# Step sizes of a selective scan made in three groups, half of the gate moved, two table uses moved

**Profile.** One profiled execution on the slowest core, in us unless ns is written; L12 is line 12 of the kernel. 1 busy time (PEld: TensorE's weight loads), 2 busy tenths in 40 slices (PEclk: granted clock), 3 DMA queues, 4 the chain that ended last, 5 costly groups with the idle time before them and its releaser, 6 DMA issues. The chain is left out here.

```text
span 631.6 us, 10822 instructions
## 1 busy us (share of the span) xinstructions
PE 521.9 (83%) x2664; PEld 401.0 (63%) x2664; DVE 449.8 (71%) x1393; ACT 363.8 (58%) x991; POOL 283.9 (45%) x289
## 2 busy tenths in 40 slices
PE   7876597886799999999989999999813999999600
PEld 5531264454577887778877789998712887888400
DVE  4556998587879789697684676567540788888658
ACT  2869784664878787795655856656410544555200
POOL 1413644434666555755126317207643455565500
PEclk9876789988999999999999999999965999999855
DMA  7221666765531133200892009602295358997395
GB/s 254 75 71 54 169 172 212 190 204 171 165 108 40 62 101 101 101 2 2 238 295 83 29 16 329 199 1 85 95 290 186 117 154 271 292 280 209 108 393 204
DMA packets 88602, 96.74 MB, mean 153 GB/s; under 512 B 7234, under 2 KB 80602, under 8 KB 87530
## 3 DMA queue, kind: packets, MB, share of 16 engines
q1 hardware_dynamic: 77498, 75.66, 39.3%
q0 software_dynamic: 6144, 17.34, 7.5%
q10 hardware_dynamic: 4912, 3.17, 1.8%
HBM read 60.20 MB, written 35.78 MB: 152 GB/s over the span
## 5 line engine op out<-in xcount | busy, mean ns | idle before, releaser
L958 PE MATMUL ps<-big 128*128 128x256 f32 (+6 forms) x1864 | 435.2, 374 | 36.9 <-DVE ps L1469 15.7
L958 PEld LDWEIGHTS ps<-big 128*128 128x128 f32 (+2 forms) x1864 | 300.5, 182 | 124.2 <-DVE ps L1469 31.0
L598 POOL TENSOR_TENSOR big<-big 128x512 f32<-128x512 f32 x64 | 86.8, 1356 | 129.4 <-DVE big L1478 105.4
L633 POOL DMA_INDIRECT dispatched<-big x64 | 62.3, 973 | 75.5 <-DVE big L1687 41.4
L662 POOL DMA_INDIRECT expert_out<-big x64 | 61.3, 958 | 56.6 <-issue 39.6
L848 ACT ACTIVATE big<-big 128x256 f32<-128x256 f32 x128 | 57.9, 502 | 45.1 <-DVE big L1600 45.0
L1589 DVE CUSTOM_DVE_ANT_0 big<-ps,big 128x256 f32<-128x256 f32 x128 | 49.2, 420 | 32.6 <-PE ps L958 31.6
L837 ACT ACTIVATE big<-big 128x256 f32<-128x256 f32 x128 | 63.4, 498 | 2.0 <-DVE big L1589 1.3
L755 ACT ACTIVATE big<-big 128x255 f32<-128x255 f32 x128 | 56.9, 498 | 1.7 <-issue 0.8
L938 ACT ACTIVATE big<-ps 128x256 f32<-128x256 f32 x64 | 24.5, 383 | 41.2 <-PE ps L1331 40.9
L1595 DVE COPY big<-ps 128x512 f32<-128x512 f32 x64 | 43.8, 684 | 2.2 <-PE ps L1201 2.2
(11 more groups left out here) (204 smaller groups left out, 644.1 us busy)
## 6 DMA issues: line engine op xcount, KB each, us to landing
dispatched<-initrec SPq DMA_DIRECT2D x8, 1092.0 KB, 8.8
big<-dispatched SPq DMA_DIRECT2D x32, 273.0 KB
big<-state_rows SPq DMA_DIRECT2D x16, 512.0 KB, 5.4
expert_out<-zeros SPq DMA_DIRECT2D x8, 1024.0 KB, 7.9
big<-in_L_ffn_w_gate SPq DMA_DIRECT2D x32, 256.0 KB
big<-in_L_ffn_w_up SPq DMA_DIRECT2D x32, 256.0 KB
big<-in_L_ffn_w_down SPq DMA_DIRECT2D x32, 256.0 KB
big<-expert_out SPq DMA_DIRECT2D x3, 2048.0 KB, 14.0
```

Of the source, the lines that this page charges most:

```text
L598: pool.tensor_tensor(place, hst[s % 2], c_row(s), ALU.mult).then_inc(prod_done, 1)
L633: pool.indirect_dma_start(xg_dram, bass.IndirectOffsetOnAxis(loc[:, (2 * b + h) % 4, i:i + 1], 0), rec[:, (2 * b + h) % 4, :], None).then_ ...
L958: mm = lambda o, a, b, s, e, **k: pe.matmul(o, a, b, start=s, stop=e, **k)
```

**Timings so far.**

| what | value |
|---|---|
| time, median of three | 632.28 us |
| profiled execution, its own time | 633.35 us |
| its span | 631.6 us |
| busy, whole span | PE 83%, DVE 71%, ACT 58%, POOL 45% |
| 26 to 45 us (steps 0 to 5) | PE 14.56, DVE 12.35, ACT 15.95 us busy |
| 45 to 75 us (steps 6 to 11) | PE 20.05, DVE 21.74, ACT 23.78 us busy, TensorE clock 0.62 |
| 91 to 151 us (steps 17 to 33) | PE 47.76, DVE 43.21, ACT 33.42 us busy, clock 0.94 |
| 151 to 240 us (attention begins) | PE 83.66, DVE 76.07, ACT 66.89 us busy, clock 1.00 |
| 240 to 400 us | PE 156.19, DVE 116.26, ACT 108.20 us busy, clock 1.00 |
| group 1 on ScalarE | Abs 1.99, Exp 1.48, Identity 1.48 us, one after the other |
| ScalarE in step 22, before its copy at 110.77 us | idle 3.14 us |

**Computes.**

```python
def _L0_xattn(hidden_states, z, ...):
    x = silu(causal_conv(in_proj(hidden_states), conv_w) + conv_b)   # u in the kernel
    dt_low, Bm, Cm = split(x_proj(x), [8, 24])
    dt = softplus(dt_proj(dt_low) + dt_proj_b)
    A = -jnp.exp(A_log)
    def step(state, inp):
        d, b, c, u = inp
        dA = jnp.exp(d[..., None] * A)
        state = state * dA + (d * u)[..., None] * b[:, None, :]
        return state, jnp.einsum('bdn,bn->bd', state, c)
    y = scan(step) + D * x
    return y * silu(z)

x = x + tanh(g_xattn[0]) * _L0_xattn(ctx, layernorm(x), ...)
x = x + tanh(g_ffn[0])   * ternary_mlp(layernorm(x))
x = x + tanh(g_xattn[1]) * masked_cross_attention(layernorm(x), ctx)   # 16 heads, 8 kv heads
x = x + tanh(g_ffn[1])   * moe(layernorm(x))                           # 64 experts, top 8
```

**Patch.**

- Group 1 becomes sequence 1 alone (256 columns), and a new group 2 holds sequences 2 and 3 (512 columns). TensorE makes the products of both in step 3. Group 2 takes Abs and Relu on ScalarE in step 9, Exp and Identity in step 18, the rounding term on VectorE in step 19, Ln on ScalarE in step 21 with a table load on each side, and the last three VectorE pieces in steps 22, 23 and 24. It waits in buffers of its own: `late_z` behind half of the gate, `late_l` in the memory of `xT`, its rounding term in the unused part of `dtu`.
- The gate is made in two halves: four tiles in step 0, four in step 33 with a table load on each side.
- Ahead of step 0, `aexp` is made before `middle(0)`, and the table of Ln is loaded by hand as soon as ScalarE has finished with Exp of group 0.
- The small sums of step 9 go to PSUM bank 0 and wait for group 1 to be read out; the turn of w2 waits for group 2.

```diff
@@ -37,6 +37,7 @@
 CH = 4
+GATE = 2 * NST + 1
 PAIRED = 2 * NST
@@ -182,12 +183,16 @@
         u = v2(uz(ND * T), ND)
+        zs_from = uz.at()
         zs = v2(uz(NT * DM), NT)
+        late_z = v2(carver(zs_from + NT // 2 * DM, U_END)(ND * 2 * L), ND)
...
         ctxT = v2(mi(NB * PADL), NB)
+        xt_from = mi.at()
         xT = [v2(mi(ND * L), ND) for _ in range(2)]
+        late_l = v2(carver(xt_from, mi.at())(ND * 2 * L), ND)
         maskb = v2(mi(NB * L), NB)
@@ -341,9 +346,21 @@
-        def dt_place(g, e, i):
-
-            return bank(5)[:, e * L:(e + 1) * L] if g == 0 else conv_place(1, e, i)
+
+
+        STEPS = ((0, L), (L, 2 * L), (2 * L, T))
+
+        def dt_place(g, e):
+
+            return (bank(5)[:, e * L:(e + 1) * L], bank(7 * e)[:, 0:L], bank(1 + e))[g]
+
+        def step_part(full, late, g):
+
+            return full[:, :, STEPS[g][0]:STEPS[g][1]] if g < 2 else late
+
+        z_of = lambda g: step_part(sp_z, late_z, g)
+        l_of = lambda g: step_part(sp_l, late_l, g)
+        d_of = lambda g: step_part(sp_d, dtu[:, :, 2 * L:], g)
@@ -700,32 +717,28 @@
                 for e in range(ND):
-                    for i, (lo, hi) in enumerate(SPLIT[g]):
-                        ins = act.activation(sp_z[:, e, lo:hi], dt_place(g, e, i), ACT.Abs, bias=dtb[:, e:e + 1])
+                    ins = act.activation(z_of(g)[:, e], dt_place(g, e), ACT.Abs, bias=dtb[:, e:e + 1])
                 ins.then_inc(abs_done, 1)
...
             def step_relu(g):
+                lo, hi = STEPS[g]
                 act.wait_ge(dt_ps, g + 1)
                 for e in range(ND):
-                    for i, (lo, hi) in enumerate(SPLIT[g]):
-                        ins = act.activation(dt[:, e, lo:hi], dt_place(g, e, i), ACT.Relu, bias=dtb[:, e:e + 1])
+                    ins = act.activation(dt[:, e, lo:hi], dt_place(g, e), ACT.Relu, bias=dtb[:, e:e + 1])
                 ins.then_inc(relu1_done, 1)
...
             def step_exp(g):
-                lo, hi = GROUP[g]
                 act.wait_ge(abs_done, g + 1)
-                act.activation(sp_z[:, :, lo:hi], sp_z[:, :, lo:hi], ACT.Exp, scale=-1.0).then_inc(exp1_done, 1)
+                act.activation(z_of(g), z_of(g), ACT.Exp, scale=-1.0).then_inc(exp1_done, 1)
...
             def step_one(g):
-                lo, hi = GROUP[g]
                 act.wait_ge(exp1_done, g + 1)
-                act.activation(sp_l[:, :, lo:hi], sp_z[:, :, lo:hi], ACT.Identity, bias=1.0).then_inc(one_done, 1)
+                act.activation(l_of(g), z_of(g), ACT.Identity, bias=1.0).then_inc(one_done, 1)
...
             def step_ln(g):
-                lo, hi = GROUP[g]
                 act.wait_ge(exp1_done, g + 1)
                 act.wait_ge(round_done, g + 1)
-                act.activation(sp_l[:, :, lo:hi], sp_z[:, :, lo:hi], ACT.Ln, bias=1.0).then_inc(ln_done, 1)
+                act.activation(l_of(g), z_of(g), ACT.Ln, bias=1.0).then_inc(ln_done, 1)
@@ -735,11 +748,12 @@
             act.activation(tg[:, :], gates[:, :], ACT.Tanh).then_inc(tanh_done, 1)
+            act.activation(aexp, alog, ACT.Exp).then_inc(a_exp, 1)
             middle(0)
...
             step_one(0)
-            act.activation(aexp, alog, ACT.Exp).then_inc(a_exp, 1)
+            act.preload_act_table(ACT.Ln)
             step_ln(0)
@@ -749,7 +763,7 @@
                 if n == 0:
-                    act.wait_ge(dt_done, 1 if b == 0 else 2)
+                    act.wait_ge(dt_done, min(b, 2) + 1)
                 wait(act, scan_done, s - 3)
@@ -760,9 +774,9 @@
-            def gate():
+            def gate(tiles):
                 act.wait_ge(ln1_nb, 1)
-                for t in range(NT):
+                for t in tiles:
                     act.activation(zs[:, t], xres[:, t, :], ACT.Silu, bias=nb1[:, t:t + 1],
@@ -891,7 +905,7 @@
                     conv_silu(1)
-                    gate()
+                    gate(range(NT // 2))
                     act.preload_act_table(ACT.Exp)
@@ -907,6 +921,9 @@
                     weight_abs(k - 7)
+                elif k == 9:
+                    step_abs(2)
+                    step_relu(2)
                 elif k in (10, 11):
@@ -922,6 +939,16 @@
                             load_heads(act, j + 2)
+                if k == 18:
+                    step_exp(2)
+                    step_one(2)
+                elif k == 21:
+                    step_ln(2)
+                    act.preload_act_table(ACT.Exp)
+                elif k == GATE:
+                    act.preload_act_table(ACT.Silu)
+                    gate(range(NT // 2, NT))
+                    act.preload_act_table(ACT.Exp)
                 for h, at in tail_at(k, 1):
@@ -1008,10 +1035,10 @@
             def step_size(g):
+                lo, hi = STEPS[g]
                 pe.wait_ge(xdbl_sb, 2 if g == 0 else 6)
                 for e in range(ND):
-                    for i, (lo, hi) in enumerate(SPLIT[g]):
-                        ins = mm(dt_place(g, e, i), dtpT[0:RANK, e * P:(e + 1) * P], xdbl[0:RANK, lo:hi], True, True)
+                    ins = mm(dt_place(g, e), dtpT[0:RANK, e * P:(e + 1) * P], xdbl[0:RANK, lo:hi], True, True)
                 ins.then_inc(dt_ps, 1)
@@ -1060,8 +1087,8 @@
                 pe.wait_ge(ternary_done, 1)
-                pe.wait_ge(abs_done, 2)
-                pe.wait_ge(relu1_done, 2)
+                pe.wait_ge(abs_done, 3)
+                pe.wait_ge(relu1_done, 3)
                 pe.wait_ge(consts, 8)
@@ -1297,12 +1324,15 @@
                     step_size(1)
+                    step_size(2)
                 elif k == 9:
...
                     pe.wait_ge(consts, 7)
+                    pe.wait_ge(abs_done, 2)
+                    pe.wait_ge(relu1_done, 2)
                     for c in range(ND):
-                        mm(bank(2)[:, NE:2 * NE], ones[:, :], gateT[:, c], c == 0, c == 1)
-                    mm(bank(2)[:, 0:2], ones[:, :], wsc[:, 0:2], True, True, skip_group_check=True).then_inc(wsum_ps, 1)
+                        mm(bank(0)[:, NE:2 * NE], ones[:, :], gateT[:, c], c == 0, c == 1)
+                    mm(bank(0)[:, 0:2], ones[:, :], wsc[:, 0:2], True, True, skip_group_check=True).then_inc(wsum_ps, 1)
                 elif k == 13:
@@ -1419,31 +1449,28 @@
             def step_relu(g):
+                lo, hi = STEPS[g]
                 dve.wait_ge(abs_done, g + 1)
                 for e in range(ND):
-                    for i, (lo, hi) in enumerate(SPLIT[g]):
-                        ins = dve.tensor_scalar(dt[:, e, lo:hi], dt_place(g, e, i), dtb[:, e:e + 1], 0.0, ALU.add, ALU.max)
+                    ins = dve.tensor_scalar(dt[:, e, lo:hi], dt_place(g, e), dtb[:, e:e + 1], 0.0, ALU.add, ALU.max)
                 ins.then_inc(relu1_done, 1)
...
             def step_round(g):
-                lo, hi = GROUP[g]
                 dve.wait_ge(one_done, g + 1)
-                link(dve.scalar_tensor_tensor(out=sp_d[:, :, lo:hi], in0=sp_l[:, :, lo:hi], scalar=-1.0,
-                                              in1=sp_z[:, :, lo:hi], op0=ALU.add, op1=ALU.subtract))
+                link(dve.scalar_tensor_tensor(out=d_of(g), in0=l_of(g), scalar=-1.0, in1=z_of(g), op0=ALU.add, op1=ALU.subtract))
                 dve.sem_inc(round_done, 1)
...
             def step_log(g):
-                lo, hi = GROUP[g]
                 dve.wait_ge(ln_done, g + 1)
-                link(dve.tensor_tensor(sp_d[:, :, lo:hi], sp_l[:, :, lo:hi], sp_d[:, :, lo:hi], ALU.subtract))
+                link(dve.tensor_tensor(d_of(g), l_of(g), d_of(g), ALU.subtract))
...
             def step_sum(g):
-                lo, hi = GROUP[g]
+                lo, hi = STEPS[g]
                 dve.wait_ge(relu1_done, g + 1)
-                dve.tensor_tensor(dt[:, :, lo:hi], dt[:, :, lo:hi], sp_d[:, :, lo:hi], ALU.add).then_inc(dt_done, 1)
+                dve.tensor_tensor(dt[:, :, lo:hi], dt[:, :, lo:hi], d_of(g), ALU.add).then_inc(dt_done, 1)
...
             def step_input(g):
-                lo, hi = GROUP[g]
+                lo, hi = STEPS[g]
                 dve.wait_ge(dt_done, g + 1)
@@ -1464,7 +1491,7 @@
                 if n == 0:
-                    dve.wait_ge(dtu_done, 1 if b == 0 else 2)
+                    dve.wait_ge(dtu_done, min(b, 2) + 1)
                 wait(dve, scan_done, s if s < LATE else s - 1)
@@ -1483,9 +1510,9 @@
-                link(dve.scalar_tensor_tensor(out=gateT[:, :, :], in0=bank(2)[:, NE:2 * NE].unsqueeze(1).to_broadcast([P, ND, NE]),
+                link(dve.scalar_tensor_tensor(out=gateT[:, :, :], in0=bank(0)[:, NE:2 * NE].unsqueeze(1).to_broadcast([P, ND, NE]),
                                               scalar=-1.0 / DM, in1=gateT[:, :, :], op0=ALU.mult, op1=ALU.add))
-                link(dve.tensor_scalar(wsc[:, 2:4], bank(2)[:, 0:2], 1.0 / (DM * HID), EPS, ALU.mult, ALU.max))
+                link(dve.tensor_scalar(wsc[:, 2:4], bank(0)[:, 0:2], 1.0 / (DM * HID), EPS, ALU.mult, ALU.max))
```

(10 more changed lines are left out.)

**Estimate beforehand.** VectorE was taken to set the pace in the first scan steps, with TensorE over 90% busy from step 33 on. Sum: 632.3 - 10.8 + 1.7 + 0.8 + 2.5 = 626.5 us, range 622.5 to 630.5.

**Outcome.** Faster: a run takes 1.0% less time than it did.

The changed kernel takes 626.05 us (median of five runs, 625.09 to 627.51) against 632.80 us for the kernel before on the same footing. The ratio is 0.9899 (0.9881 to 0.9917): faster by 1.0%, and 0.45 us from the forecast of 626.5. Timed once more, beside seven other runs of the kernel before, it took 625.82 us (621.14 to 626.99), ratio 0.9856 (0.9803 to 0.9910). Ratios and intervals are given as recorded; they need not be the quotient of the two medians.

The account below looks back on a forecast made before the run.

Parts of the forecast that it names:

- Input 6: Scan step 6: TensorE releases its input about 7.5 us after the projection lands, near 47.3 us, 6.8 us sooner.
- The smaller pieces on VectorE: Steps 6 to 9: three VectorE pieces (2.60, 1.73, about 1.73 us) shrink to a third, gaining 4.0 us more.
- The earlier table of the logarithm: Ahead of scan 0: saves 1.1 us, but TensorE's convolution, busy until 32.1 us, takes that back.
- The late work of group 2: Steps 19 to 24: 5.2 us of VectorE pieces, 1.7 paid; ScalarE's logarithm in step 21 counted at 0.8 us.
- The late half of the gate: Step 33, ahead of attention: two table loads and four gate tiles, 4.6 us on ScalarE, of which 2.5 us are paid.
- The strongest way to the other side: No later wait hides anything: 5.2, 5.7 and 4.6 us paid in full, about 637 us; chance of slower 0.06.

**Why the prediction was right, and where two of its terms were off.**

A scan here is VectorE's scan of one step, its input the product made just before it, and the lead is how much earlier than in the kernel before a scan starts.

**The main cause of the gain.** The step sizes of sequence 1 alone are 512 columns, where those of sequences 1 to 3 were 1536. VectorE, which all engines follow in the early steps, stood 7.79 us for ScalarE's Abs, Exp and Identity of the large group; with the small one it stands 0.85 us, and input 6 starts at 46.76 instead of 54.10 us. With the gate made whole in step 0 again, the small group by itself still led the kernel before by 8.2 to 8.4 us at step 10, and took 625.5 to 626.6 us; with the gate halved and the large group kept, the lead was 1.8 us and the kernel took 630.0 us. The early signal is a smaller part of it: with the gate halved and TensorE signalling the small group only after the large one, the lead was 8.3 us instead of 10.3. The rest, some 6 us, goes with the shorter pieces of both engines; it is what remains and was not measured alone.

**Input 6, forecast near 47.3 us and released by TensorE.** It started at 46.76, and its last wait, 2.75 us, was for TensorE. Right, for the reason given: TensorE still makes 1536 columns of products (4.82 us), adds a product to y and broadcasts a row. The input came 7.3 us sooner where 6.8 were forecast, but the scan behind it waited 0.63 us for GpSimd, so the lead at scan 6 is 6.7 us.

**The smaller pieces on VectorE, forecast 4.0 us.** The lead grew from 6.7 us at scan 6 to 10.3 at scan 10: 3.6 us. The three pieces took 0.67, 0.67 and 1.12 us where they had taken 2.60, 1.73 and 1.73, together 3.6 us less. The last did not shrink to a third. Two smaller things nearly cancel: a piece of step 7 took 1.43 us instead of 0.92, and a wait of 0.36 us for the logarithm is gone.

**The earlier table of the logarithm, forecast to bring nothing.** Right. VectorE finished its step-size work 0.7 us sooner and then waited 0.89 us for TensorE's row; scan 0 started at 26.77 instead of 26.73 us, and scans 1 to 3 within 0.1 us of before. Scan 2 is held by TensorE's convolution, as forecast: its input waited 2.19 us for TensorE before and 2.24 us here. In two other launches of changed kernels, with a granted clock of 1.00 from 18 to 27 us instead of 0.81, VectorE did not wait ahead of scan 0, but it still waited 1.33 us for TensorE at the input of scan 2.

**The late work of group 2 (sequences 2 and 3), forecast at 1.7 us for VectorE and 0.8 for ScalarE, cost 3.9 us.** This is one of the two terms that were mis-sized. The lead fell from 10.4 us at scan 19 to 6.4 at scan 26. The rounding term in step 19 was paid in full (1.2 us of lead, at scan 20). In step 22 VectorE's next piece (1.23 us) waited another 1.58 us for the logarithm, 2.7 us of lead. The prediction looked for idle time on ScalarE and found it, but did not ask when VectorE, in its fixed order, would come for the result. ScalarE loads the table only at 98.63 us, behind its other work, ends the logarithm at 100.98, and VectorE had been ready since about 99.4. Only the pieces of steps 23 and 24 were hidden, in waits that shrank from 4.02 to 3.03 us and from 2.77 to 1.94. With the exponential, the rounding term, the logarithm and the sum of these sequences left out, the lead was 10.2 us at scans 20 to 24 and again at 26, and the kernel took 621.1 us, so it is this work that costs it. At the last scan that kernel led the changed one by 5.0 us: another 1.2 us come in steps 30 to 33, behind a stretch where TensorE had run at the lower clock level in the changed kernel (granted 0.83 from 120 to 130 us) and had not without the late work (1.00). That the late work brings the lower clock about is not shown.

**The late half of the gate, forecast at 2.5 us, cost nothing.** This is the other term, and here the reason failed too. ScalarE did spend 4.7 us there, and its first copy of step 34 starts at 149.34 us, 3.2 us later against its neighbours than before. But the lead of the scans is 6.6 us on both sides. Two steps on, VectorE waits for GpSimd's reciprocal root of the next MLP tile, which does not depend on ScalarE: 2.35 us before, 1.15 us now. Ahead of it VectorE met only 0.95 us of ScalarE's delay, 0.41 us waiting for ScalarE and 0.54 us for TensorE, and that is spent in the shorter wait. The prediction took ScalarE's own idle share for the slack; the slack was in the wait of the engine that sets the pace. With the gate halved and nothing else of the change made, the lead did not move between scans 32 and 36 either. What the moved half is worth in time stays open: with all eight tiles in step 0 the kernel took 625.5 and 626.6 us in two sets of runs, and the changed kernel 626.05 and 625.8.

**The sum.** Forecast: 10.8 won, 1.7 + 0.8 + 2.5 paid, 5.8 kept. Measured: 10.3 won, 3.9 paid, about 6.5 kept at the last scan, 5.8 in the span and 6.75 us in the medians. The forecast of 626.5 us met 626.05 in part because a cost taken too low by 1.4 us and one taken too high by 2.5 us stood beside each other. That the shift lasts through the attention was right: 6.6 us at scan 35, 6.5 at scan 63. The strongest way to the other side, that no later wait hides anything, did not happen: of 15.5 us of work put back, 3.9 us were paid, or 5.0 us by the kernel without the late work.

**What to carry to other kernels.**

When work is cut out of a stage and hung later between the steps of a pipeline with a fixed order, price it on the engine that sets the pace: first its own pieces there, then whether the partner's result is ready when it arrives. Idle time of the partner says little; the logarithm fitted ScalarE's idle time and cost 2.7 us, the gate did not fit it and cost none. A large group that is needed late should not be one piece of work with the small part that is needed soon. And a lead per step (the same instruction's start in both traces) shows in one table what a difference of two end times, here one that two opposite errors nearly cancelled in, hides.

**What the runs showed of the hardware that was not expected.**

- **TensorE's clock decides a few tenths of a per cent here, and differs between launches of one kernel.** In the kernel with the change but all eight gate tiles in step 0, the granted clock from 100 to 110 us was 1.00 in one launch and 0.83 in the next, and the lead at the end 6.8 and 4.9 us. The mean of 0.83 mixes the two levels, 1.2 and 2.4 GHz. In the changed kernel a sum of a product into y took 2.02 us at 123.77 us, after TensorE had waited 2.36 us for VectorE shortly before (at 121.84), and 1.08 us at 127.97. That wait alone does not decide it: with the late logarithm left out TensorE also waited 2.36 us, at 117.80 us, and the like sum at 119.36 took 1.08 us. The Trainium skill, "TensorE: Matmul & The Clock Gate", Part 1, under "What's actually happening", says that the number of slow matmuls at a kernel's start varies from run to run of one kernel; these two launches show the like in the middle of one. The changed kernel itself had 0.83 in both of its traces; two traces are too few to say how much of it is chance.
- **A table load costs ScalarE 1.28 us and little more in this stream.** In step 33 the two loads start 0.02 us after the instruction ahead of them, and the next one follows 0.01 us after the load. Activations without a load between them overlap by about 0.1 us (the copy at 149.34 us takes 0.38 us and the next one starts at 149.62), so a load costs 1.4 us in all, an estimate from these rows. The Trainium skill, "ScalarE: Activation LUTs", section "What ACT_TABLE_LOAD costs", gives about 1283 ns for the load, with which the rows agree, and 1380 ns of drain on top for each switch, which no row here shows; the measurement decides.
- **The start of scan 0 moved by up to 3.1 us between launches, mostly by TensorE's pace.** It began at 26.7 us in the changed kernel and at 23.6 us in one launch with all gate tiles in step 0, though TensorE began the same sixteen matmuls at 8.3 us in both. They took 6.08 us in the kernel before (first row), 6.06 us in the changed one and 3.72 us in that launch (second row), and TensorE's next work that waits for ScalarE began at 17.64, 17.74 and 15.36 us:

```profile
8.20 6.08 PE L958 MATMUL ps<-big 128*128 128x256 f32 x16
```

```profile
8.28 3.72 PE L981 MATMUL ps<-big 128*128 128x256 f32 x16
```

  The granted clock reads 1.00 in both from 8 to 12 us, so here only the durations show the difference. Leads have to be counted from scan 0.
